# A three-stage kernel: norm on ScalarE, another order of products in the attention, border loads and ternary products moved ahead, another last pass

## The chip, the cores and the metric

The kernel runs on one core of a Trainium2 chip. The metric is device time in microseconds of one execution, the median of three. Its engines are named as in the profile: PE (TensorE, with PEld for its weight loads), DVE (VectorE), ACT (ScalarE), POOL (GpSimd), SP (SyncE, which here only queues transfers).

## What is computed

Two layers over x of 32 sequences by 256 steps by 128 features, 8192 rows. Each layer is x + s * silu(f), with s from a mixer and f from a feed-forward part, both on the layer norm of x.

```python
xn = _layernorm(x, axis=-1)
s = _L0_attn_ref(xn, ...)          # selective scan, state 256 x 16 per sequence, 256 steps
g = _silu(_L0_ffn_ref(xn, ...))    # 16 experts of 64, top 4 of 2 groups, plus a shared one
x = x + s * g
xn = _layernorm(x, axis=-1)
s = _L1_attn_ref(xn, ...)          # attention in chunks of 32 rows, 16 heads of 8, residual;
                                   # then attention over the chunks' means, added to every row
g = _silu(_L1_ffn_ref(xn, weight)) # product with weights rounded to -1, 0, 1 times their scale
x = x + s * g
```

The scan's step is h = h * dA + dB * x; its state is bounded every tenth step; dA = exp of a bounded product of a width and a rate, and the rates come from A_log by tanh and exp.

## The kernel before

Three stages run one behind the other, each a block of five instruction streams, one per engine, written out in order by hand; waits on semaphores tie the streams. Between the blocks all engines meet, and SyncE first waits for the landing of its stores. The stages hand rows over through scratch in device memory.

**Experts** (`expert_phase`, to about 686 us): 16 chunks of 512 rows. `turns` and `in_pairs` run the body over turns -2 to 15; turns 2 to 11 are a loop in pairs, the others are unrolled. SyncE's `body` stores the chunk's results and ends with the store of two diagonals. ScalarE's last body holds Abs, Tanh, Ln (L606) for the softplus between the silu operations `main` (L550).

**Scan** (`scan_phase`): 256 steps in 64 tiles of 4. SyncE loads the rates and weights, then for each tile `load(j)`: four transfers of widths (`dtb`, L972) and ten of rows (L976 to L982), in a ring of three, ahead of use: the rows of tile j are issued after the output of tile j - 3 was gated. ScalarE makes the rates (L1106, L1108). A step is: GpSimd `rate` (L1010), ScalarE tanh and exp (L1113, L1121), four VectorE operations (L1184, L1199). Products on TensorE supply the drive U and the output Y.

**Attention** (`attention_phase`): 16 chunks of 512 rows, each in two halves of 8 groups of 32 rows. In turn k the engines work on three chunks: the sum x1 and the moments of chunk k + 2 (GpSimd L1402 to L1408, VectorE bn_stats), its norm (`front_norm`, VectorE L1660), the transposes, queries, keys, values and first scores of chunk k + 1 (the front), and the softmax, contexts and projection of chunk k (the main part). TensorE's order in `body` is:

```python
transposes(k+1); values(k, 1); contexts(k, 0); queries_keys(k+1)
project(k, 0); values(k+1, 0); contexts(k, 1)
scores(k+1, 0); project(k, 1); scores(k+1, 1)
```

VectorE's is turn (32x32 transposes of the exponentials), `softmax_in` (maxima L1615, subtraction L1617), `normalise` (L1628 to L1634), moments, turn, `residual` (L1638 and the sum L1641), normalise, norm, softmax_in of the next chunk, residual. ScalarE's is exponentials (L1561), copy of the transposes (L1582), values (L1554), exponentials, queries (L1566), keys (L1572), values. The query and key products share a PSUM bank pair with the scores of half 0.

Behind the turns the means of the groups go through one more attention (the global attention), beside which VectorE rounds the ternary weights. Then comes the last pass over 16 chunks: ternary product (TensorE L1527), silu (ScalarE L1597), on VectorE the addition of the global part (`enhance`, L1710), the product with the silu (L1725) and, after TensorE's transposes (L1538), the sum with x1 (L1716), and the store (SyncE L1384).

## Time and profile before

| what | value |
|---|---|
| median of 3 runs | 1748.9 us (1741.02 to 1748.94) |
| profiled execution | 1748.5 us, its span 1746.7 us |
| PE / PEld busy | 1466.3 us (84%) / 899.8 us (52%) |
| DVE busy | 1449.6 us (83%) |
| ACT busy | 1177.8 us (67%) |
| POOL busy | 1094.8 us (63%) |
| mean granted TensorE clock | 0.901 of full |
| transfers | 245.46 MB, mean 141 GB/s |

The shares are means over three stages with different limits, so none of them says what bounds a stage. Each stage is read on its own: a window's busy times against its length, then the timeline of one turn, where an entry's bracket names how long the engine sat idle before it and who released it. A granted clock of 1.00 is 2.4 GHz, 0.5 is 1.2 GHz; a value between is a mixture of the two over the stretch. In the timeline an entry with x4 is four instructions in a row with their common duration, and entries of one engine can overlap by up to 0.1 us.

### The profile page before, as it was taken

Reading aid. Unit: us, or ns where it says so; the run is one execution under the profiler, and the core shown is the slowest. Engines: PE = TensorE matmul, PEld = TensorE weight load, DVE = VectorE, ACT = ScalarE, POOL = GpSimd, SP = SyncE. Lnnn points to the kernel's source line nnn. Section 1 sums busy time; section 2 is a strip of 40 time slices with the busy share of each in tenths; the row PEclk is TensorE's granted clock in tenths of the full one; section 3 lists DMA queues with packets and bytes.
Section 4 is the critical chain, followed back from the end, with each engine's and each line's share of the span. In section 5 each row is a group of like instructions: output and inputs, shape, how many; then the busy total and the mean of one; then the engine's idle time right before and its main releaser. Section 6 shows DMA issues by size and latency. Waiting matters only on the chain. (4 is left out here: it accounts for less than half of the span.)

```text
span 1746.7 us, 32725 instructions
## 1 busy us (share of the span) xinstructions
PE 1466.3 (84%) x10128; PEld 899.8 (52%) x10128; DVE 1449.6 (83%) x2744; ACT 1177.8 (67%) x1917; POOL 1094.8 (63%) x724
## 2 busy tenths in 40 slices
PE   4988888888899895988898898989989847877766
PEld 2444444444444452555555555555655536666653
DVE  4778788888888873899889988999899939999967
ACT  3555555555555554889889878898898826666744
POOL 3555555555555553989898887989889744444300
PEclk9999999999989998699889869898788869999988
DMA  4566555555555567756555555565565342221003
GB/s 129 129 185 186 184 166 163 163 169 174 163 164 170 172 179 236 156 152 160 143 150 153 158 145 142 149 163 151 139 164 150 105 125 67 72 72 56 18 2 96
DMA packets 274965, 245.46 MB, mean 141 GB/s; under 512 B 22688, under 2 KB 244896, under 8 KB 274848
## 3 DMA queue, kind: packets, MB, share of 16 engines
q1 hardware_dynamic: 274848, 244.04, 49.9%
q8 instruction: 57, 0.93, 0.2%
q14 instruction: 60, 0.49, 0.1%
HBM read 159.54 MB, written 84.41 MB: 140 GB/s over the span
## 5 line engine op out<-in xcount | busy, mean ns | idle before, releaser
L1010 POOL TENSOR_TENSOR s_z<-s_a,s_dtb 128x1024 f32<-128x1024 f32 x256 | 597.1, 2369 | 8.3 <-DMA s_dtb<-dt 8.3
L1035 PE MATMUL s_U<-s_dtx,s_bd 32*128 32x256 f32 x2048 | 326.0, 445 | 60.6 <-DVE s_h L1199 42.4
L328 POOL TENSOR_TENSOR m_hid<-m_hb,m_cb 128x512 f32<-128x512 f32 x128 | 201.9, 1577 | 277.0 <-DVE m_hb L681 277.0
L1184 DVE TENSOR_TENSOR s_a<-s_h,s_dA 128x512 f32<-128x512 f32 x512 | 327.2, 680 | 11.8 <-ACT s_dA L1121 11.8
L1121 ACT ACTIVATE s_dA<-s_z 128x512 f32<-128x512 f32 x512 | 288.6, 596 | 57.9 <-DVE s_a L1184 56.0
L1199 DVE TENSOR_TENSOR s_h<-s_a,s_U 128x512 f32<-128x512 f32 x460 | 294.1, 680 | 4.0 <-PE s_U L1035 3.8
L1035 PEld LDWEIGHTS s_U<-s_dtx,s_bd 32*128 32x128 f32 x2048 | 202.2, 208 | 146.5 <-issue 62.6
L1113 ACT ACTIVATE s_z<-s_z 128x1024 f32<-128x1024 f32 x256 | 266.8, 1042 | 5.0 <-POOL s_z L1010 5.0
L550 ACT ACTIVATE m_sl<-m_gu 128x512 f32<-128x512 f32 x144 | 85.7, 595 | 225.0 <-PE m_gu L386 224.7
L1076 PE MATMUL s_Y<-s_h,s_cd 128*32 128x256 f32 x2048 | 162.6, 472 | 0.0
L385 PE MATMUL m_gu<-m_xnT,m_gate_w 128*128 128x512 f32 x288 | 161.6, 645 | 0.0
L386 PE MATMUL m_gu<-m_xnT,m_up_w 128*128 128x512 f32 x288 | 153.7, 616 | 0.0
L681 DVE TENSOR_TENSOR m_hb<-m_sl,m_gu 128x512 f32<-128x512 f32 x128 | 87.8, 686 | 77.4 <-ACT m_sl L550 72.9
L397 PE MATMUL m_py<-m_hid,m_down_w 128*128 128x512 f32 x288 | 149.6, 602 | 1.5 <-POOL m_hid L328 1.5
L1076 PEld LDWEIGHTS s_Y<-s_h,s_cd 128*32 128x32 f32 x2048 | 70.9, 132 | 83.5 <-issue 49.6
L386 PEld LDWEIGHTS m_gu<-m_xnT,m_up_w 128*128 128x128 f32 x288 | 58.8, 204 | 77.1 <-issue 77.1
L397 PEld LDWEIGHTS m_py<-m_hid,m_down_w 128*128 128x128 f32 x288 | 55.9, 195 | 74.7 <-issue 68.2
L1417 POOL COPY a_x<-a_xnT 128x2048 f32 (+1 forms) x16 | 30.3, 1892 | 91.5 <-PE a_V L1444 84.9
L354 POOL TENSOR_TENSOR m_acc<-m_acc,m_tap 128x512 f32<-128x512 f32 x64 | 81.0, 1265 | 5.9 <-POOL m_rstd L347 5.4
L1066 PE MATMUL s_Y<-s_d_diag,s_xc 128*128 128x256 f32 x256 | 83.4, 454 | 0.0
L566 ACT ACTIVATE m_tap<-m_xi,m_taps 128x512 f32<-128x512 f32 x128 | 83.4, 716 | 0.0
L1561 ACT ACTIVATE a_e<-a_e 128x1024 f32<-128x1024 f32 x33 | 34.9, 1058 | 71.0 <-DVE a_e L1617 71.0
(180 smaller groups left out, 2590.7 us busy)
## 6 DMA issues: line engine op xcount, KB each, us to landing
m_cb<-cs SPq DMA_DIRECT2D x64, 512.0 KB, 8.6
bcd<-m_bcd SPq DMA_DIRECT2D x32, 1024.0 KB, 12.1
s_dtb<-dt SPq DMA_DIRECT2D x256, 128.0 KB, 2.9
s_dtx<-dtx SPq DMA_DIRECT2D x128, 128.0 KB, 3.0
s_bd<-bcd SPq DMA_DIRECT2D x128, 128.0 KB, 3.1
s_cd<-bcd SPq DMA_DIRECT2D x256, 64.0 KB, 2.7
G<-m_G SPq DMA_DIRECT2D x16, 512.0 KB, 3.0
xc<-m_xc SPq DMA_DIRECT2D x16, 512.0 KB, 11.2
```

Source lines behind the costliest of these rows:

```text
L328: pool.tensor_tensor(hid[:, s], hb[:, s], cb[:, p, j], ALU.mult).then_inc(hid_ok.sem, 1)
L385: pe.matmul(gu[:, s, 0], gate_w[:, j * P:(j + 1) * P], xnT[:, p], start=True, stop=True)
L386: pe.matmul(gu[:, s, 1], up_w[:, j * P:(j + 1) * P], xnT[:, p], start=True, stop=True).then_inc(gu_ok.sem, 1)
L397: pe.matmul(py[:], down_w[:, j], hid[:, s], start=(j == 0), stop=(j == NJ - 1)).then_inc(down_ok.sem, 1)
L681: v.tensor_tensor((hb if j < NJ - 1 else hid)[:, s], sl[:, s], gu[:, s, 1], ALU.mult).then_inc(hb_ok.sem, 1)
L1010: pool.tensor_tensor(z[:, t % ZR].rearrange("p (n d) -> p n d", n=4), a16[:], dtb[:, j % RING, t % 4].unsqueeze(1).broadcast_to([P, 4, DI] ...
L1035: mm = pe.matmul(U[:, t % 2, n // 2, n % 2 * DI:(n % 2 + 1) * DI], bd[r, s, q, n % 2 * P:(n % 2 + 1) * P], dtx[r, s, q], start=True, stop= ...
L1076: mm = pe.matmul(Y[q * B:(q + 1) * B, 0:DI], cd[:, s, q, n * B:(n + 1) * B], h[:, (4 * j + q) % HR, n * DI:(n + 1) * DI], start=False, sto ...
L1113: act.activation(z[:, t % ZR], z[:, t % ZR], ACT.Tanh, scale=-1.0 / 16).then_inc(th_ok.sem, 1)
L1121: act.activation(dA[:, at], z[:, t % ZR, at], ACT.Exp, scale=16.0).then_inc(dA_ok.sem, 1)
L1184: v.tensor_tensor(a[:, at], h[:, (t - 1) % HR, at], dA[:, at], ALU.mult).then_inc(v_ok.sem, 1)
L1199: v.tensor_tensor(h[:, t % HR, at], a[:, at], U[:, t % 2, half], ALU.add).then_inc(v_ok.sem, 1)
```

## The change

1. **Border loads.** A new class `Early` holds tensors and semaphores that outlive a stage. The scan's weights, the widths of tile 0 and its ten row transfers are issued by SyncE at the ends of expert turns 12, 13 and 14; ScalarE makes the rates in turn 15. In the scan, SyncE issues sixteen transfers for the attention (its weights but the identity, which is kept from the scan, and x, xn and g of chunks 0 and 1) after the loads of tile 6. The ring's three slots become separate tensors.
2. **Attention turns.** The norm moves from VectorE to ScalarE as Identity with scale and bias per row, behind the keys; GpSimd makes the bias with two more small operations. On TensorE the queries and keys product goes ahead of the contexts of half 0. ScalarE does the queries before the second exponential. VectorE takes the reciprocal, the group sums and the residual of half 1 at other places.
3. **Ternary work.** The weights are rounded at the start of the stage. TensorE's 16 ternary products and ScalarE's silu operations, which now write over the normed rows, are spread over the last turn, the global attention and the head of the last pass.
4. **Last pass.** For three of four chunks TensorE adds x1 in PSUM (a product with the identity, ahead of the gated transposes, which become products too) and ScalarE copies the sum out; every fourth chunk keeps VectorE's sum. Four output buffers in place of two; unrolled in place of a loop.

The tile slots, tensor names and semaphores that follow from this are left out of the diff.

```diff
+def load_widths(sp, scratch, slot, sem, j):
+    for n in range(4):
+        sp.dma_start(slot["dtb"][n * B:(n + 1) * B], by_batch(scratch, "dt", j, 0, DI)).then_inc(sem, 16)
+
+
+def load_rows(sp, scratch, slot, sem, j):
+    for r in range(2):
+        sp.dma_start(slot["dtx"][r * B:(r + 1) * B], by_batch(scratch, "dtx", j, 0, DI)).then_inc(sem, 16)
+        sp.dma_start(slot["bd"][r * B:(r + 1) * B], by_batch(scratch, "bcd", j, r * DI, DI)).then_inc(sem, 16)
+    for n in range(4):
+        sp.dma_start(slot["cd"][n * B:(n + 1) * B],
+                     by_batch(scratch, "bcd", j, 2 * DI + n * P, P)).then_inc(sem, 16)
+    sp.dma_start(slot["G"][:], scratch["G"][j * P:(j + 1) * P, :]).then_inc(sem, 16)
+    sp.dma_start(slot["xc"][:], scratch["xc"][:, j * P:(j + 1) * P].rearrange("(c p) t -> p c t", p=P)).then_inc(sem, 16)
+
...
+            def early_widths(k):
+                wait(dt_st, dt_st.at(k - 2))
+                load_widths(sp, scratch, early.ring[0], early.dt_ld[0], 0)
+
+            def early_rows(k):
+                for c in (xc_st, G_st, bcd_st[0], bcd_st[1], dtx_st):
+                    wait(c, c.at(k - 3))
+                load_rows(sp, scratch, early.ring[0], early.t_ld[0], 0)
 
...
+                if kk == MCH - 4:
+                    early_weights()
+                if kk == MCH - 3:
+                    early_widths(k)
+                if kk == MCH - 2:
+                    early_rows(k)
...
+            def rates_bounded():
+                act.wait_ge(early.a_load, 16 * 2)
+                act.activation(early.scale[:], early.scale[:], ACT.Tanh, scale=0.5).then_inc(early.aset, 1)
+                act.activation(af, af, ACT.Tanh, scale=0.5 / (5.0 + 1e-8)).then_inc(early.aset, 1)
+
+            def rates():
+                act.wait_ge(early.aset, 2)
+                act.activation(af, af, ACT.Exp, scale=10.0).then_inc(early.a_ok, 1)
...
+                if kk == MCH - 1:
+                    rates_bounded()
...
                     act.activation(abf, abf, ACT.Ln, bias=cols[:, 3:4], scale=0.5).then_inc(a_sp.sem, 1)
+                    if kk == MCH - 1:
+                        rates()
                     main(k, p, 4)
...
+            def begin_attention():
+
+                x_bt, rows = io["x_bt"], {n: scratch[n].rearrange("(t b) d -> b t d", b=B) for n in ("xn", "g")}
+                for dst, src in ((early.w, "attn_w"), (early.wt, "tern_w"), (early.ones, "ones"),
+                                 (early.jmask, "jmask"), (early.vmask, "vmask"), (early.bmask, "bmask")):
+                    sp.dma_start(dst[:], io[src]).then_inc(early.att_load, 16)
+                for k in range(2):
+                    sp.dma_start(early.x_in[:, k], x_bt[k * MT:(k + 1) * MT, :].rearrange(
+                        "(q p) d -> p q d", p=P)).then_inc(early.x_ld.sems[k], 16)
+                    for buf, name in ((early.xn_in, "xn"), (early.g_in, "g")):
+                        for b in range(2):
+                            sp.dma_start(buf[:, k, 2 * b:2 * b + 2], rows[name][k * 2 + b:k * 2 + b + 1].rearrange(
+                                "o (q p) d -> p (o q) d", p=P)).then_inc(early.x_ld.sems[k], 16)
...
-            for j in range(NTILE):
+            for j in range(EARLY, NTILE):
                 load(j)
+                if j == 6:
+                    begin_attention()
...
                     pool.tensor_scalar(rstd[:, 1], mv[:, :, 1], 1e-5, None, ALU.add).then_inc(pchain.sem, 1)
-                    pool.wait_ge(pchain.sem, pchain.at(k2))
-                    pool.tensor_tensor(rstd[:, 0], rstd[:, 1], mhalf[:], ALU.pow).then_inc(rstd_ok.sem, 1)
+                    pool.tensor_scalar(rstd[:, 2], mv[:, :, 0], -1.0, None, ALU.mult).then_inc(pchain.sem, 1)
+                    pool.wait_ge(pchain.sem, pchain.at(k2, 2))
+                    pool.sem_inc(spare, 1)
+                    pool.tensor_tensor(rstd[:, 0], rstd[:, 1], mhalf[:], ALU.pow).then_inc(pchain.sem, 1)
+                    pool.wait_ge(pchain.sem, pchain.at(k2, 3))
+                    pool.sem_inc(spare, 1)
+                    pool.tensor_tensor(rstd[:, 3], rstd[:, 2], rstd[:, 0], ALU.mult).then_inc(rstd_ok.sem, 1)
...
+            def ternary(k):
+                if k == 0:
+                    pe.wait_ge(consts, 2)
+                    pe.wait_ge(sub_ok.sem, sub_ok.at(MCH - 1, 2))
+                if k >= 2:
+                    pe.wait_ge(f_sl.sem, f_sl.at(k - 2))
+                pe.matmul(SL[:, k % 2], wt[:], chunk_of(xnT, k), start=True, stop=True).then_inc(f_ps.sem, 1)
...
                     values(k, 1, w[:, 2])
-                    contexts(k, 0)
                 if has_front(kk):
                     pe.wait_ge(xnT_ok.sem, xnT_ok.at(k1))
                     queries_keys(k1, chunk_of(xnT, k1), w[:, 0], w[:, 1])
+                if has_main(kk):
+                    contexts(k, 0)
+                if kk == MCH - 1:
+                    ternary(0)
+                    ternary(1)
                 if has_main(kk):
                     if not has_front(kk):
                         pe.wait_ge(ch_ok.sem, ch_ok.at(k, 0))
...
                     values(k1, 0, w[:, 2])
                 if has_main(kk):
                     contexts(k, 1)
+                if kk == MCH - 1:
+                    ternary(2)
                 if has_front(kk):
                     scores(k1, 0)
...
+            ternary(3)
             pe.wait_ge(means_ok, 1)
             queries_keys(K, means[:], w[:, 4], w[:, 5])
-
-            pe.wait_ge(consts, 1)
-            pe.wait_ge(ctx_ok.sem, ctx_ok.at(K, 0))
-            pe.matmul(C[:, 0, 0:1], ones[:], tern[:, 0:1], start=True, stop=True).then_inc(wsum, 1)
+            ternary(4)
+            ternary(5)
             values(K, 0, w[:, 6])
+            ternary(6)
             scores(K, 0)
-            pe.wait_ge(consts, 2)
+            def rows(k):
+                if k >= 4:
+                    ready_to_store(pe, k - 4)
+                pe.matmul(RT[k % 4], ident[:], tile_of(k, 0, MQ).rearrange("p q d -> p (q d)"), start=True, stop=False,
+                          skip_group_check=True)
+
+            for k in range(7, 12):
+                ternary(k)
+            pe.wait_ge(vb_ok.sem, vb_ok.at(K, 1))
+            rows(0)
+            rows(1)
+            pe.wait_ge(wchain, 8)
+            rows(2)
             contexts(K, 0)
+            ternary(12)
             project(K, 0, w[:, 7])
-            pe.wait_ge(g_ok, 1)
-
-            def ternary(k, p):
-                pe.matmul(SL[:, p], wt[:], chunk_of(xnT, k), start=True, stop=True).then_inc(f_ps.sem, 1)
-
-            ternary(0, 0)
-
-            def last(k, p, kk):
-                if kk is None or kk + 1 < MCH:
-                    pe.wait_ge(f_pr.sem, f_pr.at(k - 1))
-                    ternary(k + 1, 1 - p)
+
+            def turned(k):
                 pe.wait_ge(f_pr.sem, f_pr.at(k))
-                pe.wait_ge(f_out.sem, f_out.at(k - 2))
+                if k % 4 == 3 and k >= 4:
+                    ready_to_store(pe, k - 4)
                 for q in range(MQ):
-                    mm = pe.transpose(RT[:, p, q * P:(q + 1) * P], gated[:, p, q * P:(q + 1) * P], ident[:])
+                    mm = pe.matmul(RT[k % 4][:, q * P:(q + 1) * P], gated[:, k % 4, q * P:(q + 1) * P], ident[:],
+                                   start=(k % 4 == 3), stop=True, skip_group_check=True)
                 mm.then_inc(f_tp.sem, 1)
 
-            in_pairs(pe, MCH, 0, last)
+            ternary(13)
+            for k in range(MCH):
+                turned(k)
+                if k < 2:
+                    ternary(14 + k)
+                if k + 3 < MCH and k % 4 != 0:
+                    rows(k + 3)
...
+            def front_norm(k2):
+                act.wait_ge(rstd_ok.sem, rstd_ok.at(k2))
+                act.wait_ge(tp.sem, tp.at(k2, 0))
+                for q in range(MQ):
+                    ins = act.activation(xn[:, q], tile_of(k2, q).rearrange("p a d -> p (a d)"), ACT.Identity,
+                                         bias=rstd[:, 3, q:q + 1], scale=rstd[:, 0, q:q + 1])
...
                     act.activation(chunk_of(xnT, k1), TB[:], ACT.Copy).then_inc(xnT_ok.sem, 1)
                 if has_main(kk):
                     values(k, 1)
+                if has_front(kk):
+                    queries(k1, 2 * HC)
+                if has_main(kk):
                     exponentials(k, 1)
                 if has_front(kk):
-                    queries_keys(k1, 2 * HC)
+                    keys(k1, 2 * HC)
+                if has_sum(kk):
+                    front_norm(k + 2)
+                if has_front(kk):
                     values(k1, 0)
 
+            def silu(k):
+                act.wait_ge(f_ps.sem, f_ps.at(k))
+                act.activation(chunk_of(xnT, k), SL[:, k % 2], ACT.Silu).then_inc(f_sl.sem, 1)
+
+            def stored(k):
+                act.wait_ge(f_tp.sem, f_tp.at(k))
+                if k >= 4:
+                    act.wait_ge(f_st[k % 4], 16 * (k // 4))
+                act.activation(o_out[:, k % 4], RT[k % 4], ACT.Copy).then_inc(f_out.sem, 1)
+
             in_pairs(act, MCH, -2, body, tail=3)
-            queries_keys(MCH, HC)
+            for k in range(4):
+                silu(k)
+            queries(MCH, HC)
+            keys(MCH, HC)
+            silu(4)
+            silu(5)
             values(MCH, 0)
+            for k in range(6, 10):
+                silu(k)
             exponentials(MCH, 0)
-
-            def last(k, p, kk):
-                act.wait_ge(f_ps.sem, f_ps.at(k))
-                act.activation(sl[:, p], SL[:, p], ACT.Silu).then_inc(f_sl.sem, 1)
-
-            in_pairs(act, MCH, 0, last)
+            for k in range(10, 14):
+                silu(k)
+            for k in range(MCH):
+                if k % 4 != 3:
+                    stored(k)
+                if k < 2:
+                    silu(14 + k)
...
             def body(k, p, kk):
                 k1, k2 = k + 1, k + 2
                 if has_main(kk):
                     turn(k, 0)
-                    softmax_in(k, 1)
+                    sc = scores(k, 1)
+                    maxima(k, 1, sc)
+                    minus_maxima(k, 1, sc)
+                    denominators(k, 0)
                     normalise(k, 0)
                 if has_sum(kk):
                     front_moments(k2)
                 if has_main(kk):
                     turn(k, 1)
-                    residual(k, p, 0)
+                    residual(k, 0)
+                    denominators(k, 1)
+                    sums(k, 0)
                     normalise(k, 1)
-                if has_sum(kk):
-                    front_norm(k2)
                 if has_front(kk):
-                    softmax_in(k1, 0)
+                    sc = scores(k1, 0)
+                    maxima(k1, 0, sc)
                 if has_main(kk):
-                    residual(k, p, 1)
+                    residual(k, 1)
+                if has_front(kk):
+                    minus_maxima(k1, 0, sc)
+                if has_main(kk):
+                    sums(k, 1)
...
+            def product(k):
+                v.wait_ge(f_en.sem, f_en.at(k))
+                v.wait_ge(f_sl.sem, f_sl.at(k))
+                if k >= 4:
+                    v.wait_ge(f_tp.sem, f_tp.at(k - 4))
+                v.tensor_tensor(gated[:, k % 4], chunk_of(ch, k), chunk_of(xnT, k), ALU.mult).then_inc(f_pr.sem, 1)
+
+            def summed(k):
                 v.wait_ge(f_tp.sem, f_tp.at(k))
...
+                v.tensor_tensor(o_out[:, 3], RT[3], tile_of(k, 0, MQ).rearrange("p q d -> p (q d)"),
+                                ALU.add).then_inc(f_res.sem, 1)
...
+            for k in range(MCH):
+                if k + 1 < MCH:
                     enhance(k + 1)
-
-            in_pairs(v, MCH, 0, last, loop_from=2)
-            final(MCH - 1, (MCH - 1) % 2)
+                product(k)
+                if k % 4 == 1 and k > 1:
+                    summed(k - 2)
+            summed(MCH - 1)
```

## Rows read from the trace of the kernel before

**Rows 1.** Windows: us, busy us (instructions) of five engines, TensorE clock, DMA share, GB/s

```profile
1490.00:1506.00 16.00, 12.72 (x206) 10.74 (x207) 14.80 (x29) 10.61 (x20) 6.94 (x6) 1.00 0.25 73
1677.00:1690.00 13.00, 6.18 (x150) 4.41 (x149) 10.32 (x19) 3.68 (x6) 0.02 (x1) 0.69 0.00 1
1708.00:1745.00 37.00, 27.37 (x96) 12.19 (x96) 30.70 (x49) 17.27 (x22) 0.00 (x0) 0.92 0.35 107
```

**Rows 2.** Timeline of one attention turn: start, us, engine, line, operation [idle before <-releaser]

```profile
1458.91 1.95 PE L1444 MATMUL a_V<-a_w,a_x 128*128 128x128 f32 x16
...
1459.20 0.60 ACT L1582 ACTIVATE a_xnT<-a_TB 128x512 f32 x1
...
1460.90 1.57 ACT L1554 ACTIVATE a_vb<-a_V,a_vmask 128x256 f32<-128x256 f32 x4 [1.09 <-PE a_V L1444]
...
1462.80 1.06 ACT L1561 ACTIVATE a_e<-a_e 128x1024 f32<-128x1024 f32 x1 [0.34 <-DVE a_e L1617]
...
1463.76 2.41 ACT L1566 ACTIVATE a_qm<-a_S,a_jmask 128x512 f32<-128x512 f32 x4
...
1466.05 2.37 ACT L1572 ACTIVATE a_km<-a_S 32x512 f32<-32x512 f32 x4
...
1468.50 2.91 DVE L1660 TENSOR_SCALAR a_xn<-a_x,a_mv,a_rstd 128x128 f32 x4
...
1468.52 2.02 PE L1460 MATMUL a_S<-a_km,a_qm 128*128 128x128 f32 x16 [1.30 <-issue]
...
1470.81 1.95 PE L1460 MATMUL a_S<-a_km,a_qm 128*128 128x128 f32 x16
...
1472.58 1.22 DVE L1617 TENSOR_TENSOR a_e<-a_S,a_mx 128x1024 f32<-128x1024 f32 x1
...
1474.19 0.66 PE L1485 MATMUL a_TB<-a_ident,a_xn 128*128 128x128 f32 x4 [1.43 <-DVE a_ch L1638]
```

**Rows 3.** Timeline: the first exponential of turns 0, 14 and 15

```profile
1442.30 1.06 ACT L1561 ACTIVATE a_e<-a_e 128x1024 f32<-128x1024 f32 x1 [3.08 <-DVE a_e L1617]
...
1662.39 1.06 ACT L1561 ACTIVATE a_e<-a_e 128x1024 f32<-128x1024 f32 x1 [3.08 <-DVE a_e L1617]
...
1677.42 1.06 ACT L1561 ACTIVATE a_e<-a_e 128x1024 f32<-128x1024 f32 x1 [3.08 <-DVE a_e L1617]
```

**Rows 4.** The norm of turn 13 in the timeline, and one group by line

```profile
1657.77 1.08 DVE L1660 TENSOR_SCALAR a_xn<-a_x,a_mv,a_rstd 128x128 f32<-128x128 f32 x4
...
L577 ACT ACTIVATE m_xc<-m_acc,m_cols 128x512 f32<-128x512 f32 x32 | 22.9, 716 | 0.0
```

**Rows 5.** Timeline of the border from the experts to the scan

```profile
690.87 1.28 ACT L1108 ACT_TABLE_LOAD   x1
...
694.71 9.27 POOL L1010 TENSOR_TENSOR s_z<-s_a,s_dtb 128x1024 f32<-128x1024 f32 x4 [8.26 <-DMA s_dtb<-dt]
...
701.04 1.28 DVE L1184 TENSOR_TENSOR s_a<-s_h,s_dA 128x512 f32<-128x512 f32 x2 [7.54 <-ACT s_dA L1121]
```

**Rows 6.** Timeline of SyncE's queue in the scan, tiles 6 and 7

```profile
758.97 1.85 SPq L972 DMA_DIRECT2D s_dtb<-dt  x4
765.14 0.31 SPq L976 DMA_DIRECT2D s_dtx<-dtx  x1
```

**Rows 7.** Timeline of the border from the scan to the attention

```profile
1414.79 0.99 SPq L1368 DMA_DIRECT2D a_g_in<-g  x2
...
1418.75 1.26 POOL L1402 TENSOR_TENSOR a_so_in<-a_so_in,a_xn_in 128x512 f32<-128x512 f32 x1 [4.76 <-DMA a_g_in<-g]
...
1425.91 3.01 DVE L1660 TENSOR_SCALAR a_xn<-a_x,a_mv,a_rstd 128x128 f32<-128x128 f32 x4 [1.59 <-POOL a_rstd L1426]
```

**Rows 8.** Timeline of the global attention and the end of the last pass

```profile
1689.97 1.22 PE L1451 MATMUL a_S<-a_means,a_w 128*128 128x256 f32 x2 [1.48 <-DVE a_means L1688]
...
1707.83 0.42 DVE L1705 TENSOR_TENSOR a_gT<-a_TB,a_means 128x256 f32<-128x256 f32 x1 [1.31 <-PE a_TB L1476]
...
1743.17 0.69 DVE L1716 TENSOR_TENSOR a_o_out<-a_S,a_x 128x512 f32<-128x512 f32 x1 [0.65 <-DMA out<-a_o_out]
```

292 lines of the change are left out of this document (145 added, 147 removed).

## The prediction

> **What bounds the kernel now.** The page of the profile shows three stages with a border between each pair: the experts up to about 686 us, the recurrent scan up to 1412 us, then the attention and a last pass. Its chain of waits breaks off after a few microseconds, so I read the stages in the timeline instead: for each engine the busy time of a stretch, then one turn instruction by instruction. In the scan VectorE does four 128x512 steps in a row and hardly waits; the change touches that stage only through SyncE's queue. The places that it touches are the two borders, the attention's turns, the global attention and the last pass.
>
> In an attention turn VectorE is busy 14.80 us of 16, TensorE 12.72, ScalarE 10.61, GpSimd 6.94, at full TensorE clock [rows 1]. The turn is therefore at VectorE's limit: from its first exponential to the fifteenth it takes (1662.39 - 1442.30) / 14 = 15.72 us [rows 3]. The largest single piece is the norm, four 128x128 operations in 2.91 us [rows 2]; when GpSimd is idle beside it the same four take 1.08 us [rows 4]. But a second limit lies close below. Turn 14 has no norm and no moments, and takes 1677.42 - 1662.39 = 15.03 us [rows 3]. So taking the norm from VectorE and nothing else is worth 0.7 us a turn, not 2.9: a chain through ScalarE and TensorE then ends last. It reads: values product, ScalarE's 1.57 us of value copies, exponential, queries 2.41, keys 2.37, score products, maxima, subtraction [rows 2].
>
> **The change, part by part.** Everything is counted against the profiled execution: 1748.5 us, of which the span is 1746.7 and 1.8 lies around it; the median of the three runs is 1748.9, so the two agree.
>
> *Border from the experts to the scan.* The rates, the weights and the first tile are fetched and prepared in the last expert turns. Now GpSimd's first product waits 8.26 us for a transfer, from 686.45 to 694.71, and VectorE begins at 701.04, 6.3 us after it [rows 5]. New: GpSimd begins at 686.5. VectorE follows after the same 6.3 us, plus a table load of 1.28 us, because Exp was the last function loaded before and now it is a function of the experts' set; the load stands between two hyperbolic tangents and the first Exp. 686.5 + 6.3 + 1.3 = 694.1, a gain of 6.9, taken as 6.7 (8.0 if no load is needed). Against it: ScalarE's Exp of 1.06 us in the last expert turn, right behind Ln and ahead of an activation for which VectorE waits, perhaps with a load of 1.28. TensorE has earlier products queued there, so part is covered; I charge 0.5 (0 to 2.3, both wholly on the path). The twenty early transfers are queued on SyncE behind stores at turn ends, where the queue then waits for the next turn's results; that wait hides them, and at 0.46 us an issue [rows 6] the ten of the last group would cost up to 4.6 us if a store behind them were waited for at once. Net -6.2, range -8 to -4.5.
>
> A rule of the Trainium skill bears on the Exp behind Ln (ScalarE: Activation LUTs, Table sets): one set holds both exp and ln, so no load would be needed between them. The same page (What ACT_TABLE_LOAD costs) puts a switch at about 2.7 us, of which 1.4 is a drain behind the 1.28 us load; the row shows the next activation starting straight behind the load [rows 5]. By that rule the border would give 1.4 us less, and so would each of three switches around the last exponential below.
>
> *Scan.* Sixteen transfers for the attention enter SyncE's queue in tile 6. Four issues take 1.85 us, so sixteen take 7.4; the queue idles from 760.82 to 765.14 at that place [rows 6], 4.3 us. The next tile's rows are issued about 3 us late. They are issued when VectorE has five steps to go before it needs them (some 13 us, of which issue takes 4.7 and landing 2.9), so I take 0.5 for contention (0 to 4, the upper end if the 2 MB in front delay them as well). The tile buffers' new layout costs nothing: same instructions.
>
> *Border from the scan to the attention.* Only the two transfers of the scan's output remain in front of GpSimd's first sum, which now waits until 1418.75 [rows 7]; five of the seven transfers in front of it go. The present seven issues end at 1415.78 and the sum starts 3.0 us later [rows 7]; two issues end at about 1413.3, so the sum starts at 1416.3, a gain of 2.5. The reciprocal root gets two more small GpSimd operations (+0.6), and the first norm moves from VectorE, 3.01 us [rows 7], to ScalarE, 1.5: -1.5. The ternary weights' five small VectorE operations are done in the wait. Together -3.5 (-5 to -2.5).
>
> *Attention turns.* ScalarE's price for the norm: no such operation is in the trace. A copy of 128x512 takes 0.60, one with a per-partition operand 0.72 [rows 2, 4]; four value copies half as wide, with one such operand, take 1.57, or 0.39 each, and four queries copies of full width 2.41, or 0.60 each. By that slope 128 wide comes to 0.29, and 0.12 for the second operand gives 0.41, four of them 1.6 us (bounds 1.1, VectorE's own, and 2.4, the queries copies). ScalarE then has 10.4 + 1.6 = 12.0 us of work a turn and idles elsewhere. The norm stands behind the keys and needs GpSimd's root only then.
> The new chain, leg by leg. TensorE: first scores start, second scores end: 1470.81 + 1.95 - 1468.52 = 4.24; transposes behind them 0.3 net, because they no longer wait for VectorE's late addition as at 1474.19; values product 1.95. Leg 6.5 us. ScalarE: value copies 1.57, queries 2.3, exponential 1.0, keys 2.3, handovers 0.1: 7.3 us [rows 2]. The two legs make a ring of 13.8. VectorE joins it: scores end, maxima 1.2 (as the subtraction), the addition moved between (0.35, estimated from its 128x256 shape), subtraction 1.22, exponential 1.06, copy of the transposed chunk 0.60 [rows 2, 3]: that arrives about when the values product ends, so it is covered with nothing to spare. VectorE's own list is 14.80 x 15.72 / 16 = 14.5, without the norm 11.6 us, and holds a wait of about 0.5 for the second context product; from subtraction to that product it is continuous, and TensorE can start the scores only behind it, which lifts the ring to 13.9. TensorE's occupancy, 12.72 x 15.72 / 16 = 12.5, fits below. I take 14.0. Turns 0 to 13: 14 x 1.72 = 24.1; turn 14: 15.03 to 13.9, 1.1. Together -25.2. Bounds: 15.0 (the order brings nothing) gives -10; 13.7 gives -29.
>
> The Trainium skill has a rule against this step (ScalarE: Activation LUTs, Rules for kernel authors): additions and multiplications belong on VectorE, not ScalarE. Taken alone the rows agree, 1.08 on VectorE against 1.6 estimated on ScalarE. By the rule the step would lose 0.5 us a turn, 7 us in all; with GpSimd at work beside it VectorE pays 2.91, and there the row speaks against the rule.
>
> *Last turn and global attention.* The ternary products are put into TensorE's gaps, each 0.9 us at full clock and twice that at half. From 1677 to 1690 the granted clock was 0.69, a mixture of 2.4 and 1.2 GHz, with TensorE busy 6.18 of 13 us [rows 1]. The first two products stand in front of an output projection: at full clock they are covered by VectorE's transposition, at 1.2 GHz they delay it by 2.7. Taken as 0 (-0.6 to +3.5). In the global attention, 18.3 us from 1689.97 to 1708.25 [rows 8], three products come ahead of the scores (+2.6), but the values products save about 1.7 if the clock is full by then; silu work and one table load come ahead of the exponential (+0.7 to +1). Taken as +1.0 (-0.4 to +3).
>
> *Last pass.* Now three VectorE operations a chunk: 49 operations, 30.70 us busy [rows 1], 0.627 apart, and 35.6 us from 1708.25 to the end of the last sum at 1743.86 [rows 8]; a dependent pair costs each chunk another 0.2. New: 16 enhancements, 16 products, 4 sums = 36 operations; no pair is dependent directly. 35 x 0.605 + 0.9 for the last round through TensorE + 0.69 = 22.8. TensorE has three 512-wide products and four groups of transposes per four chunks, 4.6 to 5.2 us against VectorE's 5.45; ScalarE 12 copies of 0.60 and two silus, 8.4. So VectorE stays the bound, narrowly; TensorE at 1.2 GHz for the first chunks would cost 1 to 2. Stores: they move 107 GB/s now at a DMA share of 0.35 [rows 1]; in 22 us instead of 35 it is 0.56, still free. 22.8 - 35.6 = -12.8; with 0.8 for the clock of the first chunks -12.0 (-13 to -7).
>
> Sum: -6.2 + 0.5 - 3.5 - 25.2 + 0 + 1.0 - 12.0 = -45.4. 1748.5 - 45.4 = **1703.1 us**, of which the turns are more than half.
>
> **The rivals.** *The new order brings nothing.* Then turns last 15.0, as turn 14 does now: the loop gives 10 instead of 25, and the time is 1718. For it: the ring has four parties with less than 0.3 us to spare each, so one late handover puts a stage back. Against it: TensorE's wait of 1.43 us for the addition, between scores and transposes, is in the row [rows 2] and is what the order removes.
> *TensorE slow at the end.* The gaps of the last turn drop the clock to 1.2 GHz, and the ternary products then stretch everything behind them: last turn +3.5, global +3, last pass bound by TensorE, about 2 x 1.3 = 2.6 us a chunk for half of them, +8. Together 1703 + 14 = 1717. For it: 0.69 in the window of the last turn. Against: the pass itself had 0.92 [rows 1].
> *Slower than before: TensorE at half clock in the turns.* Occupancy 12.5 us becomes 25 at 1.2 GHz, the period some 25: 15 x 11 = +165, 1868 us. It decides from a mean clock of about 0.73, where 12.5 / 0.73 = 17.1 us a turn eats all other gains. For it: 0.69 as soon as TensorE's gaps grew, in the last turn. Against it: 1.00 in the turns, with longer gaps than the new turn has [rows 1].
> *The borders do not move*, as other transfers or the closing of a stage hold them: +9, 1712; inside the range.
>
> **How the numbers follow.** Forecast 0.64 (its own range 1694 to 1712: loop 13.8 to 14.5 us, borders and tail within their bounds); new order brings nothing 0.16; TensorE slow at the end 0.14; both of these 0.04 (1731); half clock in the turns 0.02. The range goes from 1693, the good ends together, to 1722, which takes in each of the first two rivals alone. About 0.5% (9 us) is what a measurement of this kernel can tell from no change. Faster by more than that needs under 1740: 0.96. Within it 0.02, slower 0.02.
>
> **What would show it.** VectorE's first scan step about 7 us earlier counted from the first one's border; GpSimd's first sum in the attention 4 us after the stage opens; norms on ScalarE at 0.3 to 0.45 us each; 14.0 us from exponential to exponential, with TensorE's transposes straight behind the scores; the last pass 23 us with VectorE at 0.9 busy and a clock over 0.9. Wrong would be: periods at 15, table loads inside the turns, scores waiting for the context product by more than 0.3 us, the clock at 0.5 while ternary products run, or VectorE waiting for rows in tile 7.

## The result, and the profile after

The changed kernel takes **1701.4 us**, the median of 4 runs (1697.59 to 1705.03); the kernel before, timed beside it, 1746.26 us, the median of 4 (1741.02 to 1748.94). The ratio is 0.9743, 95% interval 0.9703 to 0.9783: faster by 2.6%. The prediction was 1703.1 us, range 1693 to 1722. The profiled execution took 1705.03 us, its span 1703.2; against the 1748.5 of before that is -43.5 us, where -45.4 was predicted.

The page of the kernel after, the busy times of part 1 and the granted clock of part 2 (40 equal slices, in tenths of full speed):

```profile
PE 1465.5 (86%) x10216; PEld 904.0 (53%) x10216; DVE 1393.5 (82%) x2668; ACT 1202.6 (71%) x1990; POOL 1101.4 (65%) x756
...
PEclk9999999999999999677799897988799887999999
```

The shares of busy time hardly say anything here. The stages do, each read from the first or last instruction of its kind in the timeline (us):

| stage | before | after | difference | predicted |
|---|---|---|---|---|
| start to VectorE's first scan step | 701.04 | 695.20 | -5.8 | -6.2 |
| to the scan's last gated row | 706.57 | 708.84 | +2.3 | +0.5 |
| to the first exponential of the attention | 34.69 | 30.22 | -4.5 | -3.5 |
| turns 0 to 14 | 235.12 | 208.38 | -26.7 | -25.2 |
| last turn, to the queries of the global attention | 12.55 | 13.34 | +0.8 | 0 |
| global attention, to the end of gT | 18.28 | 17.60 | -0.7 | +1.0 |
| last pass, to the end of the last sum | 35.61 | 26.84 | -8.8 | -12.0 |
| end | 2.84 | 2.78 | -0.1 | 0 |

The same kinds of windows as in [rows 1], of the kernel after: a turn and more of the attention, the last turn, the last pass (columns: busy time and count of each engine, granted clock, DMA share, GB/s).

```profile
1553.00:1569.00 16.00, 14.40 (x281) 12.43 (x281) 13.28 (x28) 12.93 (x26) 8.89 (x12) 1.00 0.22 66
1643.00:1656.00 13.00, 9.04 (x149) 4.64 (x148) 8.85 (x15) 6.93 (x11) 0.01 (x1) 0.87 0.01 1
1674.00:1701.00 27.00, 24.11 (x150) 18.66 (x150) 21.74 (x36) 8.96 (x15) 0.00 (x0) 1.00 0.46 142
```

In the turns VectorE fell from 14.80 to 13.28 us of 16, TensorE rose to 14.40. In the last pass TensorE is the busiest at a clock of 1.00, and VectorE, which was to be the bound, is busy 21.74 of 27.

One attention turn of the kernel after, from the timeline (the answer to [rows 2]):

```profile
1503.76 1.06 ACT L1669 ACTIVATE a_e<-a_e 128x1024 f32<-128x1024 f32 x1 [0.96 <-DVE a_e L1765]
...
1505.48 1.57 ACT L1662 ACTIVATE a_vb<-a_V,e_vmask 128x256 f32<-128x256 f32 x4 [0.18 <-PE a_V L1534]
...
1506.92 2.44 ACT L1674 ACTIVATE a_qm<-a_S,e_jmask 128x512 f32<-128x512 f32 x4
...
1510.15 2.37 ACT L1682 ACTIVATE a_km<-a_S 32x512 f32<-32x512 f32 x4
...
1512.84 2.05 PE L1550 MATMUL a_S<-a_km,a_qm 128*128 128x128 f32 x16
1512.95 0.36 DVE L1780 RECIPROCAL a_rden<-a_C 128x32 f32<-128x32 f32 x1 [0.56 <-PE a_C L1561]
...
1513.44 1.65 ACT L1690 ACTIVATE a_xn<-a_x,a_rstd 128x128 f32 x4 [0.93 <-POOL a_rstd L1507]
...
1516.95 0.60 PE L1575 MATMUL a_TB<-e_ident,a_xn 128*128 128x128 f32 x4
...
1517.38 1.95 PE L1534 MATMUL a_V<-e_w,a_x 128*128 128x128 f32 x16
...
1517.65 1.06 ACT L1669 ACTIVATE a_e<-a_e 128x1024 f32<-128x1024 f32 x1 [0.97 <-DVE a_e L1765]
```

The period is 1517.65 - 1503.76 = 13.89 us, in turns 0 to 14 alike (13.88 to 13.96); the last of them took 15.03 before [rows 3]. The norm stands on ScalarE, four in 1.65 us (estimated 1.6). The transposes follow the scores without the wait of 1.43 us in [rows 2], and the ring is as laid out: value copies, queries, keys, scores, transposes, values product.

ScalarE in the last expert turns, the timeline of the kernel before (its first silu behind Ln) and of the kernel after:

```profile
666.85 0.60 ACT L550 ACTIVATE m_sl<-m_gu 128x512 f32<-128x512 f32 x1
...
662.78 1.28 ACT L705 ACT_TABLE_LOAD   x1
664.07 1.15 ACT L705 ACTIVATE m_ab<-m_ab,m_cols 128x1024 f32<-128x1024 f32 x1
665.24 1.28 ACT L674 ACT_TABLE_LOAD   x1
666.53 1.06 ACT L674 ACTIVATE e_a<-e_a 128x1024 f32<-128x1024 f32 x1
667.61 1.28 ACT L636 ACT_TABLE_LOAD   x1
668.90 0.60 ACT L636 ACTIVATE m_sl<-m_gu 128x512 f32<-128x512 f32 x1
```

Between Ln and Exp stands a load of its own, 1.28 us. Together with Exp it delays the next silu from 666.85 (before) to 668.90, although this execution ran 0.3 us ahead of the one before at that point: on ScalarE that is the full 2.3 us of the bound. The rule of the Trainium skill (ScalarE: Activation LUTs, Table sets) that one set holds both functions therefore saved no load here. The loads start 0.02 us behind the activation ahead of them, and the next activation 0.01 us behind the load, so the drain that the same page of the Trainium skill adds (What ACT_TABLE_LOAD costs) does not show either. The prediction read this from [rows 5], which hold only the load at 690.87; Exp follows it at 692.16 in the trace.

The scan stage opened only 1.0 us later than before (687.32 against 686.36), so in this execution more than half of the 2.3 us was covered.

The scan of the kernel after, at the tile that follows the sixteen early transfers (timeline; the bracket is the wait and its releaser):

```profile
763.78 1.88 SPq L120 DMA_DIRECT2D s_dtb<-dt  x4
...
769.05 11.61 POOL L1099 TENSOR_TENSOR s_z<-e_a,s_dtb 128x1024 f32<-128x1024 f32 x5 [2.46 <-DMA s_dtb<-dt]
...
770.89 0.42 DVE L1292 TENSOR_TENSOR s_yg<-s_G,s_Y 128x256 f32<-128x256 f32 x1
...
773.96 2.08 PE L1125 MATMUL s_U<-s_dtx,s_bd 32*128 32x256 f32 x8 [3.65 <-DMA s_xc<-xc]
...
787.28 0.42 DVE L1292 TENSOR_TENSOR s_yg<-e_G,s_Y 128x256 f32<-128x256 f32 x1 [2.32 <-PE s_Y L1166]
```

GpSimd waits for the tile's widths, TensorE for its last transfer, and then TensorE works at 1.2 GHz: eight input products take 2.08 us instead of 1.13. From one gated row to the next it takes 16.39 us, where the steps without a norm take 9.90 at the full clock and the same step of before 9.96.

The last pass of the kernel after, TensorE and VectorE's sums:

```profile
1682.88 0.69 DVE L1874 TENSOR_TENSOR a_o_out<-a_S,a_x 128x512 f32<-128x512 f32 x1 [1.34 <-PE a_S L1639]
...
1683.54 1.95 PE L1639 MATMUL a_V<-e_ident,a_gated 128*128 128x128 f32 x16
...
1685.33 1.08 PE L1620 MATMUL a_V<-a_x,e_ident 128*128 128x512 f32 x2
...
1686.25 1.05 PE L1639 MATMUL a_S<-e_ident,a_gated 128*128 128x128 f32 x8
...
1687.14 1.02 PE L1620 MATMUL a_V<-a_x,e_ident 128*128 128x512 f32 x2
...
1688.00 1.05 PE L1639 MATMUL a_S<-e_ident,a_gated 128*128 128x128 f32 x8
...
1688.89 1.02 PE L1620 MATMUL a_S<-a_x,e_ident 128*128 128x512 f32 x2
1689.09 0.69 DVE L1874 TENSOR_TENSOR a_o_out<-a_S,a_x 128x512 f32<-128x512 f32 x1 [0.70 <-PE a_S L1639]
```

TensorE has no gap in this stretch. Four chunks take 1689.09 - 1682.88 = 6.21 us: a turned chunk 0.89 apart (8 records), rows 0.87 apart. In the kernel before, the transposes of a chunk were 4 records of 0.66 us.

### The profile page after: what moved, and what is told of

Read it like the earlier page. It is cut to its first block and busy times, and to the rows that moved or that the text cites. A ratio compares the mean times of both kernels' runs of the same rounds, so it can differ in the third digit from the quotient of the medians.

```text
span 1703.2 us, 32818 instructions
## 1 busy us (share of the span) xinstructions
PE 1465.5 (86%) x10216; PEld 904.0 (53%) x10216; DVE 1393.5 (82%) x2668; ACT 1202.6 (71%) x1990; POOL 1101.4 (65%) x756
## 5 line engine op out<-in xcount | busy, mean ns | idle before, releaser
L1099 POOL TENSOR_TENSOR s_z<-e_a,s_dtb 128x1024 f32<-128x1024 f32 x168 | 392.3, 2369 | 2.5 <-DMA s_dtb<-dt 2.5
L1125 PE MATMUL s_U<-s_dtx,s_bd 32*128 32x256 f32 x1344 | 207.9, 432 | 30.6 <-DVE s_h L1282 26.3
L1099 POOL TENSOR_TENSOR s_z<-e_a,e_dtb 128x1024 f32<-128x1024 f32 x88 | 206.3, 2372 | 0.0
L1125 PEld LDWEIGHTS s_U<-s_dtx,s_bd 32*128 32x128 f32 x1344 | 128.6, 202 | 84.9 <-DVE s_h L1282 30.1
L1125 PE MATMUL s_U<-e_dtx,e_bd 32*128 32x256 f32 x704 | 119.4, 464 | 20.6 <-DVE s_h L1282 16.4
L1166 PE MATMUL s_Y<-s_h,s_cd 128*32 128x256 f32 x1344 | 105.7, 469 | 0.0
L1125 PEld LDWEIGHTS s_U<-e_dtx,e_bd 32*128 32x128 f32 x704 | 72.5, 217 | 52.8 <-DVE s_h L1282 21.4
L1166 PEld LDWEIGHTS s_Y<-s_h,s_cd 128*32 128x32 f32 x1344 | 46.3, 131 | 54.3 <-issue 33.8
```

What stands on the lines that cost most here:

```text
L1099: pool.tensor_tensor(z[:, t % ZR].rearrange("p (n d) -> p n d", n=4), a16[:], dtb[j % RING][:, t % 4].unsqueeze(1).broadcast_to([P, 4, DI] ...
L1125: mm = pe.matmul(U[:, t % 2, n // 2, n % 2 * DI:(n % 2 + 1) * DI], bd[s][r, q, n % 2 * P:(n % 2 + 1) * P], dtx[s][r, q], start=True, stop= ...
L1166: mm = pe.matmul(Y[q * B:(q + 1) * B, 0:DI], cd[s][:, q, n * B:(n + 1) * B], h[:, (4 * j + q) % HR, n * DI:(n + 1) * DI], start=False, sto ...
```

## The experiments

Each starts from the changed kernel. In all profiled executions with the changed kernel's code, border 2 from the stage's opening, turns 0 to 14, the global attention and the last pass repeat to 0.2 us, so their verdicts are read from the profile. The other three do not: the opening of the scan stage came between 687.11 and 688.71 us, the scan took 688.7 to 714.3 us, and the last turn to the scaled means 12.99 to 13.29 us, once 11.60 at the full clock.

**The norm on VectorE again**, the new order kept.

```diff
                     keys(k1, 2 * HC)
-                if has_sum(kk):
-                    front_norm(k + 2)
...
                     normalise(k, 1)
+                if has_sum(kk):
+                    front_norm(k2)
```

> The changed kernel with one part undone: the four norm operations of each attention turn are on VectorE again (between the second context's transposition and the maxima of the next turn), the new order of products and all else stays. Theory A (both parts are needed; VectorE's own list was the bound): its list without the norm was put at 11.6 us a turn, with 2.91 it is 14.5, and two waits of about 0.5 us for TensorE stay, so the period from first exponential to first exponential goes from 13.89 to 15.1 to 15.7 us, and the time rises by 18 to 26 us. Rival B (the product order alone made the gain, the norm could have stayed): period at most 14.3 us, the time rises by under 6 us. Border 2 gets about 1.5 us longer by either, since the first norm is VectorE's again.

Measured: 1728.12 us (4 runs, 1719.56 to 1729.65), ratio to before 0.9893 (0.9847 to 0.9938). The mean period is 15.26 us in turns 0 to 13 (by turns 15.22 and 15.5, and 14.25 in turn 13, whose norm took 1.08 us beside an idle GpSimd), and 13.88 in turn 14, which has no norm. Border 2 from the opening to the first exponential took 26.9 us instead of 25.7. VectorE's row:

```profile
1524.01 0.45 DVE L1777 STREAM_TRANSPOSE a_ctxT<-a_ctx_q 128x256 f32<-128x256 f32 x1
1524.38 2.33 DVE L1805 TENSOR_SCALAR a_xn<-a_x,a_mv,a_rstd 128x128 f32 x4
1526.63 1.21 DVE L1750 TENSOR_REDUCE a_mx<-a_S 128x32 f32<-128x1024 f32 x1
```

The norm costs VectorE 2.33 us here and 2.03 in the turns between; 1.37 us end up in the period. In this turn VectorE waits 0.80 us for the exponential and 0.56 for the second contexts and hardly otherwise, while ScalarE waits 5.1 to 5.4 us for VectorE. The order alone is worth 15.72 - 15.26 = 0.46 us a turn. The rule of the Trainium skill against the step (ScalarE: Activation LUTs, Rules for kernel authors) is not borne out in these turns: 1.65 us on ScalarE against 2.03 to 2.33 on VectorE. Against VectorE's 1.08 us beside an idle GpSimd it would be.

**The old order again**, the norm kept on ScalarE.

```diff
                     values(k, 1, w[:, 2])
+                    contexts(k, 0)
                 if has_front(kk):
                     pe.wait_ge(xnT_ok.sem, xnT_ok.at(k1))
                     queries_keys(k1, chunk_of(xnT, k1), w[:, 0], w[:, 1])
-                if has_main(kk):
-                    contexts(k, 0)
...
+                    exponentials(k, 1)
                 if has_front(kk):
                     queries(k1, 2 * HC)
-                if has_main(kk):
-                    exponentials(k, 1)
...
                     maxima(k1, 0, sc)
+                    minus_maxima(k1, 0, sc)
                 if has_main(kk):
                     residual(k, 1)
-                if has_front(kk):
-                    minus_maxima(k1, 0, sc)
```

> The changed kernel with the other part undone: in the attention turns TensorE, ScalarE and VectorE take products, copies and additions in the old order again (first context ahead of queries and keys, second exponential ahead of the queries' copies, subtraction ahead of the second addition), the norm stays on ScalarE. Theory A (both are needed): the chain of turn 14 of the kernel before bounds it, so the period is 15.0 us, or up to 16 if ScalarE's 1.65 us of norms falls into that chain; the time rises by 14 x 1.1 to 15 x 2, 15 to 30 us. Rival B (moving the norm alone made the gain): period at most 14.2 us, the time rises by under 5 us. In theory A TensorE's transposes wait again for the second addition, about 1.4 us a turn.

Measured: 1728.95 us (10 runs, 1717.32 to 1738.87), ratio 0.9891 (0.9861 to 0.9920). Period 15.05 us, turn 14 15.03: turn 14 of the kernel before was the right witness, and ScalarE's 1.65 us of norms disappear in that chain. VectorE now waits 2.02 us a turn for the scores. The transposes wait for the addition again, but 0.7 and not 1.4 us:

```profile
1516.63 0.66 PE L1575 MATMUL a_TB<-e_ident,a_xn 128*128 128x128 f32 x4 [0.69 <-DVE a_ch L1789]
```

Each part alone gives 0.46 or 0.67 us a turn, both 1.83, more than the sum. With the norm on VectorE the better order does not get below 15.26, as VectorE's list then ends last; with the old order the shorter list does not get below 15.05, as the chain does. Only both together get to 13.89. Both rival readings, "the order alone" and "the norm alone", are out.

**Exp at ScalarE's end of the expert stage**, ahead of its last silu.

```diff
-                    if kk == MCH - 1:
-                        rates()
...
             turns(act, body)
+            rates()
             weighed_sum(MCH - 1)
```

> The changed kernel with the rates' Exp moved from behind Ln in the last expert turn to ScalarE's end of that stage, behind its last copy. Theory A (Exp and its table load of 1.28 us sat on the path of the last expert turn, and the load behind it in the scan too): the scan stage opens about 1.3 us earlier (686.1 instead of 687.4), as the last hidden product came 1.3 us later relative to the kernel before; ScalarE's 2.3 us for load and Exp then fit between its last copy and the opening; and as Exp was its last function, the load of 1.28 us ahead of the first exponential of the scan goes, so VectorE's first step comes 2.6 us earlier in all, at about 692.6 instead of 695.2. Rival B (the delay was covered, the border is held by the transfers or by closing the stage): opening within 0.4 us of 687.4 and VectorE's first step at 693.9 to 695.2.

Measured: 1699.4 us (4 runs, 1698.08 to 1705.01), ratio 0.9747 (0.9707 to 0.9786). The scan stage opened at 686.27 us; the nine profiled executions with the changed kernel's expert code opened it at 687.11 to 688.71. The three later executions with Exp out of the way opened it at 685.99 to 686.09. So Exp and its load were in part on the path of the last expert turn, at 0.8 to 2.4 us. VectorE's first step came at 694.14 and not at 692.6. It stayed 7.87 us behind the opening: the last silu loaded its own table, and Exp's had to be loaded again in the scan. Half of theory A is shown, half fell; the mended version below puts Exp behind that silu.

**The early loads of the attention spread**, one behind each tile's rows.

```diff
-                if j == 6:
-                    begin_attention()
+                if j >= 6:
+                    next(begin_attention, None)
```

> The changed kernel with the sixteen early transfers of the attention issued one behind the rows of each tile load from tile 6 on, instead of all sixteen between two tiles. Theory A (SyncE's queue is what stops the scan at that place: the rows of a tile come late, TensorE starves and drops to 1.2 GHz, and one step from gated row to gated row takes 16.39 instead of 9.96 us): that step is back at 10 to 11 us and GpSimd and TensorE do not wait for a transfer in tiles 6 and 7. Since later steps caught up (the lead over the kernel before is 3.70 us before the stall, -2.73 behind it and 3.57 at the end of the scan), the scan as a whole is 0 to 6 us shorter. Rival B (the stall is TensorE's clock, not the queue): a step of over 14 us stays somewhere in tiles 5 to 8 and the scan's length is unchanged. Border 2 is the same by either.

Measured: 1694.7 us (4 runs, 1692.55 to 1700.09), ratio 0.9723 (0.9684 to 0.9761). The step is back at 9.89 us, and GpSimd has no wait there:

```profile
760.22 7.05 POOL L1103 TENSOR_TENSOR s_z<-e_a,e_dtb 128x1024 f32<-128x1024 f32 x3
767.20 14.07 POOL L1103 TENSOR_TENSOR s_z<-e_a,s_dtb 128x1024 f32<-128x1024 f32 x6
```

So SyncE's queue was the cause of the stall, +6.5 us in the first profile where +0.5 (0 to 4) had been charged. Over the nine profiled executions with all sixteen loads at once this step took 13.96 to 17.57 us in eight and 9.91 in one; in the four with the loads spread it took 9.89 to 9.96. The scan as a whole took 695.7 us, 13 less than in the changed kernel where 0 to 6 was expected, and the stall accounts for only half of that. That its price in the first comparison looked like 2.3 us has another reason, which the swap in TensorE's queue below shows.

**The rows left out of the last pass**: the residual of twelve of sixteen chunks is missing from the output, so TensorE has 3.6 us of work per four chunks.

```diff
-                pe.matmul(RT[k % 4], ident[:], tile_of(k, 0, MQ).rearrange("p q d -> p (q d)"), start=True, stop=False,
-                          skip_group_check=True)
...
-                                   start=(k % 4 == 3), stop=True, skip_group_check=True)
+                                   start=True, stop=True, skip_group_check=True)
```

> The changed kernel without the twelve products of the last pass that add the residual rows to the accumulator: the residual of twelve of sixteen chunks is left out of the output. Theory A (the last pass is bound by TensorE, 6.20 us per four chunks, of which the turned chunks are 4 x 0.89 and the rows 3 x 0.87 us): TensorE keeps 3.6 us per four chunks, VectorE with its 9 operations of 0.6 (5.45 us) becomes the bound, and from gT to the end of the last sum it takes 22.8 to 23.8 us instead of 26.8. Rival B (the handovers between VectorE and TensorE bound it, not TensorE's work): 26 us or more.

Measured: 23.4 us from gT to the end of the last sum. VectorE's groups of that stretch (busy us, mean ns, then idle time):

```profile
L1869 DVE TENSOR_TENSOR a_gated<-a_ch,a_xnT 128x512 f32<-128x512 f32 x16 | 10.9, 686 | 0.0
L1861 DVE TENSOR_TENSOR a_ch<-a_ch,a_gT 128x512 f32<-128x512 f32 x15 | 10.3, 685 | 0.0
L1875 DVE TENSOR_TENSOR a_o_out<-a_S,a_x 128x512 f32<-128x512 f32 x4 | 2.8, 688 | 1.5 <-PE a_S L1640 1.5
```

VectorE runs without a gap until its last sum. The count of VectorE's work in the prediction, 22.8 us, was right to 0.6; in the changed kernel it was not the bound.

**One chunk in four as transposes.**

```diff
+                    if k % 4 == 3:
+                        mm = pe.transpose(a, b, ident[:])
+                    else:
+                        mm = pe.matmul(a, b, ident[:], start=False, stop=True, skip_group_check=True)
```

> The changed kernel with the turned chunk that gets no rows (every fourth) as four transposes instead of four products by the identity. Theory A (in the last pass a fp32 product by the identity costs TensorE twice what the transpose cost in the kernel before: 0.89 against about 0.45 us a chunk, and TensorE is the bound): 0.4 to 0.5 us less per four chunks, the period of the sums goes from 6.20 to 5.7 to 5.8 us and the pass from 26.8 to 25.0 to 25.3 us. Rival B (the transpose costs the same here, the price is the 128x128 identity weight's load or a handover): 26.5 us or more.

Measured: one run, 1699.38 us; the pass takes 25.02 us and the period of four chunks is 5.75. The two forms stand side by side on TensorE:

```profile
1687.26 1.05 PE L1643 MATMUL a_S<-e_ident,a_gated 128*128 128x128 f32 x8
1688.15 1.02 PE L1620 MATMUL a_V<-a_x,e_ident 128*128 128x512 f32 x2
1689.01 0.60 PE L1641 MATMUL a_S<-e_ident,a_gated 128*128 128x128 f32 x4
1689.45 1.02 PE L1620 MATMUL a_S<-a_x,e_ident 128*128 128x512 f32 x2
```

Next start after 0.89 for the product, 0.44 for the transpose.

**The first three ternary products behind the last turn.**

```diff
-                    ternary(0)
-                    ternary(1)
...
-                    ternary(2)
...
+            for k in range(3):
+                ternary(k)
             ternary(3)
```

> The changed kernel with the first three ternary products behind the last turn instead of within it. Theory A (in the last turn TensorE's gaps drop its clock and the two products ahead of the output projection took 3.50 us instead of 1.9, so the projection came 1.9 us late): from the last turn's first exponential (1642.64) to the scaled means (1655.93) it takes 12.5 us, as before the change, instead of 13.3; the products, now four in a row with TensorE at half clock, hold the queries of the global attention up by 2 to 5 us instead. The total is slower by 1 to 4 us. Rival B (the ternary work in the last turn was free, the 0.8 us comes from the two additions' new order): 13.3 us stays.

Measured: one run, 1705.12 us. The last turn to the scaled means 12.52 us (13.29 in the changed kernel), from there to the end of gT 20.65 (17.66). The turn gains 0.8 and the global attention loses 3.0: the early products are worth 2.2 us.

**Input products ahead of the norm in the scan.**

```diff
-                if t % STEPS == 0:
-                    norm(t)
                 if t + 2 < L:
                     drive(t + 2)
+                if t % STEPS == 0:
+                    norm(t)
```

> The changed kernel with one swap in TensorE's queue of the scan: at each of the 26 bounded steps the input products of the step after next are issued ahead of the norm's product, not behind it. Theory A (the same scan code took 705 to 714 us in the profiled runs so far, since TensorE waits 1.4 us for ScalarE's squares at a norm, sometimes falls to 1.2 GHz there, and then the contraction of a tile takes 3.6 instead of 1.9 us and VectorE waits 2.2 to 2.5 us, once or twice a time): the 1.1 us of input products fill that wait, the long steps of 12 to 15 us between gated rows become 11 us, and the scan gets 20 to 45 us shorter. Rival B (the clock falls for the load of the chip, or the steps are long for another reason): scan within 5 us of 709.

Measured: 1724.56 us (4 runs, 1716.33 to 1732.34), and a scan of 720.3 us. Theory A fell, and B's number did too. Steps with a norm went from 10.97 and 11.30 to 11.4 and 11.6 us, as the norm's product now comes later, and the long steps stayed. TensorE's rows show why:

```profile
752.71 1.13 PE L1125 MATMUL s_U<-s_dtx,s_bd 32*128 32x256 f32 x8 [0.62 <-DVE s_h L1282]
753.77 0.86 PE L1135 MATMUL s_N<-s_ssq,e_blocks 128*128 128x1 f32 x4
754.56 3.30 PE L1166 MATMUL s_Y<-s_h,s_cd 128*32 128x256 f32 x32
757.79 1.13 PE L1125 MATMUL s_U<-s_dtx,s_bd 32*128 32x256 f32 x8
```

The clock falls in the middle of work, with 0.62 us as the only wait in the 2.5 us before, the contraction takes 3.30 instead of 1.93 us, and behind it the clock is full again. So the wait at the norm is not what decides. What brings these spells stays open. What they do is plain: with the same scan code as the changed kernel, the stage took 688.7 to 714.3 us in eight profiled executions, and its mean granted clock went with it, 0.89 in the shortest and 0.84 in the longest. That is 148 and 234 us at 1.2 GHz, worked out as twice the missing share of the clock times the stage. One of them is the 708.84 in the table, and before has only the one of 706.57; so +2.3 is no price of the queue, it is a stall of 6.5 us and the difference of two draws. For the same reason the stall does not show in the length of the stage: the eight executions average 705 us and the four with the loads spread 702, less apart than either set is within itself.

**Three mends together**: the spread loads, the transposes, and Exp behind the last silu and copy.

```diff
             weighed_sum(MCH - 1)
             rows(MCH - 1)
+            rates()
```

> The changed kernel with three mends at once: the loads of the attention spread over the tiles from 6 on (as e4_spread_loads), the chunk without rows as transposes (as e6_one_transpose), and the rates' Exp as ScalarE's very last function of the expert stage, behind its last silu and its last copy. The new part is the last one. In e3_exp_at_end the Exp stood ahead of that silu, whose table load threw Exp's table out again, and VectorE's first scan step came 7.87 us after the opening, as in the changed kernel. Theory A (the load in the scan hangs on which function was loaded last): no table load stands ahead of the first exponential of the scan, VectorE's first step comes 6.6 us after the opening, the opening itself stays at 686 to 686.5, so the step is at 692.6 to 693.2 instead of 695.2. Rival B (ScalarE's end is then the last thing to arrive at the border): opening 687 or later. Sum against the changed kernel: -6.5 for the stall of tiles 6 and 7, -2.4 for Exp, -1.8 for the last pass, 1701.4 - 10.7 = 1690.7 us; the clock's spells in the scan give or take 5 us.

Measured: 1699.66 us (6 runs, 1691.79 to 1702.79), ratio 0.9734 (0.9692 to 0.9775). The time misses the sum, the stages meet it: opening at 686.09, first scan step at 692.55, no load ahead of the scan's first exponential, step at tile 6 9.96, last pass 25.0. ScalarE at the border:

```profile
682.86 1.28 ACT L674 ACT_TABLE_LOAD   x1
684.15 1.06 ACT L674 ACTIVATE e_a<-e_a 128x1024 f32<-128x1024 f32 x1
688.65 1.06 ACT L1199 ACTIVATE s_z<-s_z 128x1024 f32<-128x1024 f32 x1 [3.44 <-POOL s_z L1102]
690.90 1.06 ACT L1199 ACTIVATE s_z<-s_z 128x1024 f32<-128x1024 f32 x1 [1.19 <-POOL s_z L1102]
691.86 1.10 ACT L1207 ACTIVATE s_dA<-s_z 128x512 f32<-128x512 f32 x2
```

The tangents and exponentials of the scan follow Exp without a load. By chance this execution also kept the full clock in its last turn, and that tells what the half clock costs there:

```profile
1640.20 1.95 PE L1531 MATMUL a_S<-a_xnT,e_wt 128*128 128x512 f32 x4 [1.69 <-DVE a_e L1771]
1642.00 0.59 PE L1569 MATMUL a_TB<-a_ctxT,e_w 128*128 128x256 f32 x2
```

The two ternary products take 1.95 us, as against 3.50 in the changed kernel, and the turn 11.60 us instead of 13.29.

**One ternary product ahead of the projection, not two**, with the three mends.

```diff
                 if kk == MCH - 1:
                     ternary(0)
-                    ternary(1)
...
-                    ternary(2)
+                    ternary(1)
...
+            ternary(2)
             ternary(3)
```

> e9_three_mends with the ternary products of the last turn dealt out one by one: the first stays ahead of the output projection, the second goes behind the second contexts, the third behind the turn. Theory A (TensorE's gap ahead of the projection holds one product at 1.2 GHz, 1.75 us, and not two): the last turn takes 12.5 to 12.9 us from its first exponential to the scaled means instead of 13.3, and the queries of the global attention start at most 0.6 us later, so the two together gain 0 to 0.8 us. Rival B (work only moves): what the turn gains the global attention loses, or more, as in e7_ternary_late, where the turn won 0.8 and the global attention lost 3.0 us. In the time of the whole kernel neither can be told.

Measured: 1695.34 us (6 runs, 1681.98 to 1701.60), ratio 0.9700 (0.9654 to 0.9746). Last turn 12.34 us, from the means to gT 17.75: the turn gains 0.95 us and the global attention loses 0.1, a little more than the 0 to 0.8 expected for the two together.

**The changed kernel and the mended one side by side.**

> The changed kernel unaltered, to be timed in the same turns as e12_mended_again. Theory A (the mends of e10_one_in_the_turn are worth what the stages showed, 6.5 us in tiles 6 and 7, 2.4 to 2.8 at the border and 1.8 in the last pass, some 11 us): this kernel is at 1698 to 1706 us and the mended one 8 to 13 us below it. Rival B (the scan's spells at 1.2 GHz take back most of it, since the stage waits for the clock and not for the transfers): the two are less than 5 us apart. In the profile the period of the attention turns is 13.89 us again, and the step into tile 6 is over 14 us.

> e10_one_in_the_turn unaltered, beside e11_changed_again on one chip. Theory A: 1688 to 1696 us, 8 to 13 us under e11_changed_again. Rival B: less than 5 us under it. In the profile: VectorE's first scan step at 692.5, the step into tile 6 at 9.9 to 11 us, the last pass 25.0 us from gT's end to the last sum's end.

Measured: the changed kernel 1708.63 us (6 runs, 1700.76 to 1719.98), ratio 0.9796 (0.9755 to 0.9837); the mended one 1694.16 (6 runs, 1690.19 to 1701.00), ratio 0.9717 (0.9683 to 0.9752). The difference of the medians is 14.5 us; the means over all runs of either, 10 and 12 on more than one chip, are 1705.5 and 1694.7, 10.8 us apart. The stages promised 8 to 13 us: the first figure is above that and the second within it, and with a spread of 11 to 20 us among six runs of one kernel the runs do not decide between them. Rival B, under 5 us, is out. The mended kernel beats the changed one and the one before. In the profile: first scan step at 692.50, last pass 25.0, step at tile 6 9.90. Two expectations missed: the changed kernel's median lay above 1698 to 1706 us, and its step into tile 6 was 9.91 us in this execution. The steps before it took 14.97, 9.90, 12.12 and 14.89 us. TensorE, at 1.2 GHz from 756.8 to 777.3 us, had already made VectorE late, which would cover the lateness of the rows; GpSimd still waited:

```profile
770.29 13.99 POOL L1099 TENSOR_TENSOR s_z<-e_a,s_dtb 128x1024 f32<-128x1024 f32 x6 [3.38 <-DMA s_dtb<-dt]
```

## Why the prediction came out, step by step

- *Border 1*, -6.2 against -5.8. GpSimd's first product and VectorE's first step came as laid out, 7.76 us apart (687.44 and 695.20) against 7.6. The mis-sized term is Exp in the last expert turn: charged at 0.5, it cost the opening 1.0 us in the compared execution and 0.8 to 2.4 over nine. "TensorE has earlier products queued there, so part is covered" held there, where 1.0 of 2.3 us came through, but not in each of the others. The load between Ln and Exp, left as "perhaps", was there.
- *Scan*, +0.5 (0 to 4). The step "issued when VectorE has five steps to go" failed. It looked at the rows and took the queue's idle time from 760.82 to 765.14 for cover, but that idle time stands behind the next tile's widths, issued at 758.97 [rows 6]. The sixteen issues, which ended at 763.23, pushed the widths to 763.78 in a kernel that was 3.7 us ahead at that point, and they were in only at 769.05. And no price was set on TensorE's work at 1.2 GHz behind that wait. The spread loads show 6.5 us. That the table has +2.3, inside the range, is the draw of the scan's length and no merit of the forecast.
- *Border 2*, -3.5 against -4.5. The first sum came 2.79 us behind the opening, 6.60 before [rows 7]: -3.8 and not -2.5, as the sum started 1.9 us behind the end of the two issues left in front of it, where 3.0 had been taken over from seven in a row. The norm's move gave 1.3 (26.94 against 25.68 us, predicted 1.5). The rest, +0.6, fits the two small GpSimd operations, which no run took out by themselves.
- *Turns*, -25.2 against -26.7: 13.89 us for a ring computed at 13.9. The 14.0 was rounded up for nothing, and over fifteen turns that is the whole difference. Both halves of the argument, VectorE's list and the chain of turn 14, were shown by undoing one part each.
- *Last turn*, 0 against +0.8: the half clock was named, with 2.7 us as the delay of the projection; it was 2.2, of which VectorE waited 1.9. In the one execution at the full clock the turn gave 0.9 back.
- *Global attention*, +1.0 against -0.7. The scores started 0.3 us earlier behind the queries than before, since the values product at full clock (1.95 us instead of 3.63) made up for the three products ahead of it. The exponential came 0.65 us late for its load, where 0.7 to 1 was charged. What the sum lacked is the end: contexts and projection, which ran at 1.2 GHz before, were 1.0 us shorter (from the first context product to the end of gT 3.3 us instead of 4.3).
- *Last pass*, -12.0 against -8.8. This is the step that failed: "TensorE has three 512-wide products and four groups of transposes per four chunks, 4.6 to 5.2 us". The diff replaces the transpose by a product with the identity, which is what lets it add to the rows; its price was taken from the transpose. It is 0.89 and not 0.44 us, so TensorE has 6.2 us and is the bound over VectorE's 5.45. Leaving out the rows (23.4 us) and one transpose in four (25.0) show both sides. The 0.8 us charged for a slow clock at the start was not needed, as the clock was 1.00, so the error of this step is 4.0 us and not 3.2.

The errors leave 1.9 us in the sum, since they partly cancel, and that is luck: the length of the scan alone differs by 25.6 us between executions of one code. The forecast of the turns, more than half of the gain, is what came true by its mechanism. Two of the prediction's own signs of being wrong did appear, the wait for the rows of tile 7 (TensorE's for the last of them, and VectorE's for TensorE) and a last pass of 26.8 us where 23 was expected. Of the rivals, "the new order brings nothing" is refuted by 13.89. "TensorE slow at the end" happened only in the last turn, for 0.8 of its 14 us. The other two did not happen.

## What to carry to other kernels

Where two limits lie close together, undo each part alone before giving a gain to one of them: here each was worth 0.5 to 0.7 us a turn and both together 1.8. Look at what an added operation is on its engine: an fp32 transpose that must accumulate becomes a product and cost TensorE twice as much here. And put a batch of early loads into a queue one by one, since all of them at once hold back the rows that the stage lives on.

## What the runs showed of the hardware

- In fp32, a 128x128 product by the identity starts the next one 0.22 us later (8 records for four), a transpose 0.11 us (4 records).
- Exp directly behind Ln brought a table load of 1.28 us. Whether a stage begins with a load depends on the last function of the stage before: with Exp last there was none, with silu last one of 1.28 us.
- TensorE's granted clock fell in the scan with hardly a wait ahead of it (0.62 us), and the stage's length went with it: 688.7 us at a mean of 0.89, 714.3 us at 0.84, for one code. At this spread a gain of 2 us can be shown in a stage's rows, but not in the time of the kernel.
